# A Mamba layer and a mixture of experts on one core: the projections to u one step later in the order of the steps, x's transposes spread, and ScalarE's silus at other places

## The chip, the cores and the metric

The kernel runs on one core of one Trainium2 chip. The time is the device time of one execution in microseconds (us). Before the change three runs took 2978.29, 2984.97 and 2987.96 us; the median is 2984.97 us. The execution that was profiled took 2986.94 us, and its trace spans 2985.2 us from the first to the last instruction.

## The reference

The input is x of shape (8, 512, 512): 8 sequences of 512 tokens with 512 features, all in 32-bit floats.

1. The attention part is a Mamba block. `xn = rmsnorm(x)`, `xs, res = split(xn @ W_in)` with 1024 channels each, `u = silu(causal convolution of xs over 4 tokens)`. From u come `dt_r` (128 features), `B` and `C` (16 states each), and `delta = softplus(dt_r @ W_dt + b_dt)`.
2. The selective scan runs over the 512 tokens, for 1024 channels by 16 states: `h = h * exp(delta * A) + delta * u * B`, and `y = sum over the states of h * C`, plus `u * D`.
3. `out = (y * silu(res)) @ W_out + x`, then `x1 = layernorm(x + out)`.
4. The second part is a mixture of 8 experts (two for each token) and one shared expert, with `silu(x1 @ w1) * (x1 @ w3) @ w2`, and another layernorm.

## The kernel before

The Mamba part takes one sequence of 512 tokens after another (`sequences(body)`, eight bodies written out). Each body has 32 steps, k = 0 to 31. Eight steps are one group of two channel blocks (a block is 128 channels), and a step covers two states of both blocks, so that it has four scans of 128 partitions by 512 tokens. In a step the engines do this:

- GpSimd (POOL) makes the scans' inputs `delta * u * B` in one operation of 128x2048 (L462, two steps ahead), and weighs the odd state of the step before with C (L470) in the 20 of 32 steps that are not in `ODD_ON_DVE`.
- ScalarE (ACT) makes the four decays `exp(delta * A)` (L662), each into one of three PSUM banks (ps2 to ps4). `next_decay(k, j)` makes the decay of the scan that comes three scans later, and it waits until the scan that used the bank has ended. So ScalarE leads VectorE by three scans at most. It also copies a row of C to PSUM (`copy_c`, L670) for VectorE.
- VectorE (DVE) runs the four scans (L957) and weighs the even state (L965), in a step of `ODD_ON_DVE` the odd state too.
- TensorE (PE) adds the weighed states into y by transposing matmuls (L842), 8 for each weighed state.

All other work is cut into jobs, which the table `JOBS_AT` puts into the steps' two halves. A job is (kind, index, which sequence relative to the present one). TensorE fills PSUM bank 6 or 7 (the jobs take the two in turn, `banks_of`), and it waits until the job before it in that bank was taken out. ScalarE or VectorE takes the result out (`consume`): a job of the first half at the end of the same step, a job of the second half in the next step behind the second scan. The kinds are: `xt`, x's transposes of one 128-token tile (TensorE L788, ScalarE L582); `u`, a projection of x to one block (TensorE L795; ScalarE L591 applies the first tap, VectorE L917 the other three); `res` (L795, L614); `dt` and `bc` (L800), `delta` (L803, L605 and L610); `fin`, the transposes of y (L826, VectorE L931), `out`, the product with W_out (L831, VectorE L938 or L941); and for the shared expert of the sequence before `x1t` (L807, L618), `h` (L814, L623), `v` (L814, VectorE L927) and `down` (L818, L820, L632). The result of `down` is stored by ScalarE's queue from the one tile `shared_y` (L640), and the next `down` may be taken out only when the store before it has landed.

ScalarE's order in a step is written by hand in `body`: decay 0, perhaps a copy of C, `consume` of the second half of the step before, decay 1, decay 2, a copy of C, `consume` of the first half, decay 3, and then the larger pieces: `take_y` (L678, at k = 0, 8, 16, 24), the stages of softplus (`clamp_lack` L558, `soft_exp` L541 to L545, `soft_log` L551 and L553), `make_su` (L566), at step 3 the squares of x. Last come the silus: `silu_res` of the first half of the channels at step 0, `silu_u` of its first half and `silu_res` of the second at step 16, `silu_u` of the second half and `silu_h` at step 19. A silu needs another table than the decays, so each of these three places has two table loads, one ahead of the silus and one behind them (L760). ScalarE, like every engine, works in the order written.

The eighth sequence has no successor, so it has no `u`, `dt` or `xt`. Behind the eight sequences comes the mixture of experts, which the change does not touch.

Of the kernel before, what the change touches and what calls it, by code (L numbers as in the profile page):

```python
# [16 lines left out]
GB = BLK // 2  # L17
# [39 lines left out]
    19: ((("out", 0, 0),), (("dt_begin", 0, 1),)),  # L57
    20: ((("bc_begin", 0, 1),), (("dt", 0, 1),)),
    21: ((("bc", 0, 1),), (("delta", 0, 1),)),
    22: ((("delta", 1, 1),), (("out", 1, 0),)),  # L60
    23: ((("out", 2, 0),), ()),
    24: ((("out", 3, 0),), (("v", 0, -1),)),
    25: ((("res", 0, 1),), ()),
    26: ((("fin", 4, 0), ("fin", 5, 0)), (("v", 1, -1),)),
    27: ((("res", 1, 1),), ()),
# [19 lines left out]
EXP_AT = {5: (2, 0), 12: (3, 0), 22: (0, 1), 30: (1, 1)}  # L85
LN_AT = {6: (2, 0), 13: (3, 0), 23: (0, 1), 31: (1, 1)}
LACK_AT = {7: (2, 0), 14: (3, 0), 24: (0, 1), 1: (1, 0)}
CLAMP_AT = {8: (2, 0), 15: (3, 0), 25: (0, 1), 2: (1, 0)}
DELTA_AT = {9: (2, 0), 16: (3, 0), 26: (0, 1), 3: (1, 0)}
DU_AT = {10: (2, 0), 17: (3, 0), 27: (0, 1), 4: (1, 0)}  # L90
# [92 lines left out]
def mamba(nc, t, counters):  # L183
    ctx = ExitStack()
    with ctx:
# [318 lines left out]
        def _(act):  # L504
# [197 lines left out]
            def body(b, past, last):  # L702
# [8 lines left out]
                for k in range(STEPS):  # L711
# [42 lines left out]
                    if k in SILU_RES_AT and not (first and k == 0):
                        silu_res(b, SILU_RES_AT[k])
                    if k == SILU_H_AT and past:
                        silu_h(b - 1)
                    if (k in SILU_U_AT and not last or k in SILU_RES_AT and not (first and k == 0) or first and k == GB + 1
                            or k == SILU_H_AT and past):
# [904 lines left out]
```

## Time and profile before

| | before |
|---|---|
| median of 3 runs | 2984.97 us |
| lowest, highest | 2978.29, 2987.96 us |
| profiled execution | 2986.94 us |
| its span | 2985.2 us |
| PE, DVE, ACT, POOL busy | 81%, 68%, 58%, 67% of the span |
| mean granted TensorE clock | 0.911 |

The shares are over the whole span, of which the last 830.60 us are the mixture of experts, where VectorE, ScalarE and GpSimd have little to do. What matters for the change is the time of one sequence's 32 steps, and within it the idle time of the engine that goes through without a pause.

### The profile page before, as it was taken

How to read it: one execution, taken by the hardware profiler on the slowest of the kernel's cores; microseconds unless marked ns; L12 is line 12 of the kernel's file. 1: busy time of each engine (PE TensorE's matmuls, PEld its weight loads, DVE VectorE, ACT ScalarE, POOL GpSimd, SP SyncE). 2: the span in 40 equal slices, each digit the busy share in tenths (PEclk: the TensorE clock that was granted, in tenths of full speed). 3: DMA queues.
4: the chain of work that ended last, by engine and by line, in shares of the span. 5: the costliest groups of instructions: out<-in, count | busy, mean ns of one | idle time of the engine just before them, and what ended most of it. 6: DMA issues, size and time to landing. Idle time of an engine off the chain costs nothing. (4 is left out here: it accounts for less than half of the span.)

```text
span 2985.2 us, 31042 instructions
## 1 busy us (share of the span) xinstructions
PE 2409.1 (81%) x9769; PEld 1441.7 (48%) x9769; DVE 2023.4 (68%) x2349; ACT 1725.5 (58%) x2702; POOL 1990.2 (67%) x750
## 2 busy tenths in 40 slices
...
...
GB/s 120 158 159 147 177 174 152 160 162 181 150 178 162 157 153 183 174 147 186 160 165 156 164 175 163 169 159 179 128 160 234 67 64 64 68 67 64 64 134 295
DMA packets 188606, 446.48 MB, mean 150 GB/s; under 512 B 21784, under 2 KB 21912, under 8 KB 187160
## 3 DMA queue, kind: packets, MB, share of 16 engines
...
## 5 line engine op out<-in xcount | busy, mean ns | idle before, releaser
L957 DVE TENSOR_TENSOR_SCAN v<-ps,v 128x512 f32<-128x512 f32 x1024 | 1198.1, 1206 | 128.6 <-ACT ps L662 125.3
L462 POOL TENSOR_TENSOR v<-du,b_bc 128x2048 f32<-128x2048 f32 x256 | 1160.6, 4542 | 123.0 <-PE ps L842 108.5
L662 ACT ACTIVATE ps<-delta,a_neg 128x512 f32<-128x512 f32 x1024 | 693.1, 691 | 361.9 <-DVE v L957 359.8
L795 PE MATMUL ps<-xn_t,w_in 128*128 128x512 f32 x1024 | 524.4, 661 | 180.6 <-DVE u L917 116.3
L842 PEld LDWEIGHTS ps<-ident,v 128*128 128x128 f32 x4096 | 489.9, 146 | 205.0 <-issue 136.2
L842 PE MATMUL ps<-ident,v 128*128 128x128 f32 x4096 | 541.0, 282 | 52.6 <-POOL v L470 44.8
L470 POOL TENSOR_TENSOR v<-v,c_bc 128x1024 f32<-128x1024 f32 x160 | 378.7, 2367 | 106.7 <-DVE v L957 106.7
...
L965 DVE TENSOR_TENSOR v<-v,ps 128x1024 f32<-128x1024 f32 x352 | 420.5, 1194 | 20.1 <-ACT ps L670 20.0
L795 PEld LDWEIGHTS ps<-xn_t,w_in 128*128 128x128 f32 x1024 | 207.4, 213 | 427.2 <-issue 232.5
L1294 PE MATMUL moe_ps<-w,xt 128*128 (+1 forms) x1200 | 373.3, 465 | 1.8 <-ACT xt L1383 1.5
L1294 PEld LDWEIGHTS moe_ps<-w,xt 128*128 128x128 f32 x1200 | 225.0, 193 | 117.0 <-issue 6.2
L1527 DVE TENSOR_TENSOR gated<-moe_ps,act_h 128x352 f32<-128x352 f32 x75 | 39.3, 524 | 348.2 <-ACT act_h L1389 348.2
L670 ACT ACTIVATE ps<-c_bc 128x512 f32<-128x512 f32 x352 | 211.3, 600 | 110.5 <-DVE v L965 103.3
L831 PE MATMUL ps<-w_out,sres 128*128 128x512 f32 x512 | 239.1, 612 | 12.0 <-DVE acc L941 9.5
L917 DVE SCALAR_TENSOR_TENSOR u<-ps,conv_w,u 128x511 f32<-128x511 f32 (+2 forms) x192 | 143.7, 749 | 150.7 <-ACT u L591 146.1
L1389 ACT ACTIVATE act_h<-moe_ps 128x352 f32<-128x352 f32 x75 | 34.8, 464 | 348.8 <-PE moe_ps L1294 348.8
L1308 PE MATMUL moe_ps<-w,gt 128*128 (+3 forms) x450 | 206.8, 595 | 1.8 <-DVE gt L1536 1.8
L814 PE MATMUL ps<-x_in,w_f 128*128 128x512 f32 x336 | 164.1, 634 | 22.0 <-DVE sres L931 22.0
L831 PEld LDWEIGHTS ps<-w_out,sres 128*128 128x128 f32 x512 | 96.5, 199 | 116.8 <-issue 98.4
L1535 DVE COPY gt<-moe_ps 128x256 f32<-128x256 f32 x75 | 31.8, 424 | 168.2 <-PE moe_ps L1300 168.2
L1414 ACT ACTIVATE y<-moe_ps 128x512 f32<-128x512 f32 x71 | 42.4, 597 | 142.2 <-PE moe_ps L1308 142.2
...
## 6 DMA issues: line engine op xcount, KB each, us to landing
...
c_bc<-bc_rows_dram SPq DMA_DIRECT2D x512, 256.0 KB, 3.7
w_in<-w_in_dram SPq DMA_DIRECT2D x128, 256.0 KB, 2.9
...
```

The costliest lines, as they stand in the source:

```text
L462: pool.tensor_tensor(v[:, k % RING_V], du[:, GW * g:GW * (g + 1)].unsqueeze(2).to_broadcast(each), b_bc[:, k % RING_BC].unsqueeze(1).to_br ...
L470: pool.tensor_tensor(h, h, c_bc[:, k % RING_BC, 1].unsqueeze(1).to_broadcast([P, GW, L]), ALU.mult).then_inc(odd_weighed, 1)
L662: act.activation(da_ps[s % RING_DA][:], delta[:, blk], ACT.Exp, scale=a_neg[:, blk, state:state + 1]).then_inc(da_made, 1)
L670: act.activation(c_ps[:], c_bc[:, k % RING_BC, n], ACT.Copy).then_inc(c_copied, 1)
L795: last = pe.matmul(bank[:], w_in[:, n % W_RING, c], xn_t[:, c, :], start=c == 0, stop=c == KC - 1)
L814: last = pe.matmul(bank[:], w_f[:, n % F_RING, c], x1_t[:, c], start=c == 0, stop=c == KC - 1)
L831: last = pe.matmul(bank[:], sres[:, g * GB + j, tt * P:(tt + 1) * P], w_out[:, g * GB + j], start=j == 0, stop=j == GB - 1)
L842: return pe.matmul(y_ps[tt // 2][:, (tt % 2 * GW + j) * P:(tt % 2 * GW + j + 1) * P], src[:, tt * P:(tt + 1) * P], ident[:], is_transpose= ...
L957: dve.tensor_tensor_scan(h, da_ps[s % RING_DA][:], h, 0.0, ALU.mult, ALU.add).then_inc(scanned, 1)
L965: dve.tensor_tensor(h, h, c_ps[:].unsqueeze(1).to_broadcast([P, GW, L]), ALU.mult).then_inc(weighed, 1)
L1294: last_mm = pe.matmul(out[:, 0:HID], xt[:, 0, c], w13[:, e, c, lo:lo + HID], start=c == 0, stop=c == KC - 1)
L1308: last_mm = pe.matmul(y_ps[:], gt[0:hi - lo, n], w2[0:hi - lo, e, n], start=n == 0, stop=n == len(HC) - 1)
```

## The change

The table `JOBS_AT` is written anew. `u` 0 to 7 move from steps 11 to 18 (second half) to steps 12 to 19. `fin` 0 to 3, `h`, `out` 0, `dt`, `bc`, `delta` 0 and 1 and `out` 1 move one step later too, and with them the stages of softplus of channel group 3 and of the next sequence's group 0 (`EXP_AT`, `LN_AT`, `LACK_AT`, `CLAMP_AT`, `DELTA_AT`, `DU_AT`), the store of x1, the loads behind it and the last layernorms. `SKIP_AT` (`make_su`), `take_y` and `ODD_ON_DVE` stay. The four `xt` jobs, which stood in pairs in 9 (second half) and 10 (first), stand alone in four halves, 9 second to 11 first. `x1t` follows half a step later. `delta` 4 moves from the first half of step 4 to the second half of step 3. Between steps 23 and 27, `out` 3, `res` 0 and 1, `fin` 4 and 5 and `v` 0 and 1 change places.

The silus are issued by a new function `silus`, at one of three places in a step: 0 behind the first `consume`, 1 behind decay 1, 2 at the end. `silu_res` of the first half goes to (step 1, place 2), the pair of step 16 to (17, 0), the pair of step 19 to (20, 1).

```diff
-    9: ((("res", 7, 0),), (("xt", 0, 1), ("xt", 1, 1))),
-    10: ((("xt", 2, 1), ("xt", 3, 1)), (("x1t", 0, -1), ("x1t", 1, -1))),
-    11: ((("x1t", 2, -1), ("x1t", 3, -1)), (("u", 0, 1),)),
-    12: ((("fin", 0, 0),), (("u", 1, 1),)),
+    9: ((("res", 7, 0),), (("xt", 0, 1),)),
+    10: ((("xt", 1, 1),), (("xt", 2, 1),)),
+    11: ((("xt", 3, 1),), (("x1t", 0, -1), ("x1t", 1, -1))),
+    12: ((("x1t", 2, -1), ("x1t", 3, -1)), (("u", 0, 1),)),
+    13: ((("fin", 0, 0),), (("u", 1, 1),)),
...
-SILU_U_AT = {16: 0, 19: 1}
-SILU_RES_AT = {0: 0, 16: 1}
+
+SILU_U_AT = {(17, 0): 0, (20, 1): 1}
+SILU_RES_AT = {(1, 2): 0, (17, 0): 1}
+SILU_H_AT = (20, 1)
...
-LAYERNORM_AT = {7: (0, 1), 9: (2, 3)}
-SILU_H_AT = 19
+LAYERNORM_AT = {7: (0, 1), 11: (2, 3)}
...
+            def silus(b, k, place, past, last):
+                at = k, place
+                u_now, res_now = at in SILU_U_AT and not last, at in SILU_RES_AT and not (past == 0 and SILU_RES_AT[at] == 0)
+                if u_now:
+                    silu_u(b + 1, SILU_U_AT[at])
+                if res_now:
+                    silu_res(b, SILU_RES_AT[at])
+                if at == SILU_H_AT and past:
+                    silu_h(b - 1)
+                if u_now or res_now or at == SILU_H_AT and past:
+                    act.preload_act_table_set(EXP_LN)
...
+                    silus(b, k, 0, past, last)
                     next_decay(k, 1)
+                    silus(b, k, 1, past, last)
```

ScalarE around steps 0 and 1 of a sequence from the third on, before: `y_t<-ps0` is `take_y` at the end of step 0, the DMA above it stores the third `down`, `shared_y<-ps7` takes out the fourth.

```order
L678 ACTIVATE y_t<-ps1 128x512
L532 ACT_TABLE_LOAD
L532 ACTIVATE sres<-sres 128x2048
L760 ACT_TABLE_LOAD
L662 ACTIVATE ps3<-delta,a_neg 128x512
L632 ACTIVATE shared_y<-ps7 128x512
L662 ACTIVATE ps4<-delta,a_neg 128x512
L640 DMA out_dram<-shared_y 128x512
L662 ACTIVATE ps2<-delta,a_neg 128x512
L670 ACTIVATE ps5<-c_bc 128x512
```

The same place after:

```order
L679 ACTIVATE y_t<-ps1 128x512
L663 ACTIVATE ps3<-delta,a_neg 128x512
L633 ACTIVATE shared_y<-ps7 128x512
L663 ACTIVATE ps4<-delta,a_neg 128x512
L641 DMA out_dram<-shared_y 128x512
L663 ACTIVATE ps2<-delta,a_neg 128x512
L671 ACTIVATE ps5<-c_bc 128x512
L663 ACTIVATE ps3<-delta,a_neg 128x512
L533 ACT_TABLE_LOAD
L533 ACTIVATE sres<-sres 128x2048
L691 ACT_TABLE_LOAD
L663 ACTIVATE ps4<-delta,a_neg 128x512
```

The silu of `res` with its two loads went from ahead of step 1's decays and `shared_y` to behind them; behind it now stands step 2's first decay.

ScalarE around steps 16 to 18, before: `small_rows` is the last part of `h` 2 in step 16, `u<-ps6` a first tap, `su` is `make_su` at the end of step 17.

```order
L627 ACTIVATE small_rows<-ps7 8x512
L662 ACTIVATE ps3<-delta,a_neg 128x512
L678 ACTIVATE y_t<-ps1 128x512
L528 ACT_TABLE_LOAD
L528 ACTIVATE u<-u 128x2048
L532 ACTIVATE sres<-sres 128x2048
L760 ACT_TABLE_LOAD
L662 ACTIVATE ps4<-delta,a_neg 128x512
L591 ACTIVATE u<-ps6,conv_b,conv_w 128x512
L662 ACTIVATE ps2<-delta,a_neg 128x512
```

The same place after:

```order
L679 ACTIVATE y_t<-ps1 128x512
L559 ACTIVATE soft_ln<-soft_ln 128x1024
L663 ACTIVATE ps4<-delta,a_neg 128x512
L592 ACTIVATE u<-ps6,conv_b,conv_w 128x512
L529 ACT_TABLE_LOAD
L529 ACTIVATE u<-u 128x2048
L533 ACTIVATE sres<-sres 128x2048
L691 ACT_TABLE_LOAD
L663 ACTIVATE ps2<-delta,a_neg 128x512
L663 ACTIVATE ps3<-delta,a_neg 128x512
L671 ACTIVATE ps5<-c_bc 128x512
L624 ACTIVATE gated_t<-ps7 96x512
```

The first tap of one `u` now stands ahead of the silus instead of behind them, and the clamp of softplus (L559) ahead of that tap. Behind the silus stand decays 1 and 2 of step 17, a copy of C and `h` 2, and only in step 18 the next tap.

TensorE in steps 26 and 27, before: `y_t` are the transposes of `fin` 4 and 5, `w_f` the product of `v` 1, ps6 and ps7 the two banks of the jobs.

```order
L826 MATMUL ps7<-ident,y_t 128x128 x4
L826 MATMUL ps6<-ident,y_t 128x128 x4
L842 MATMUL ps0<-ident,v 128x128 x4
L842 MATMUL ps1<-ident,v 128x128 x4
L814 MATMUL ps7<-x_in,w_f 128x512 x4
```

The same place after:

```order
L803 MATMUL ps7<-xn_t,w_in 128x512 x4
L850 MATMUL ps0<-ident,v 128x128 x4
L850 MATMUL ps1<-ident,v 128x128 x4
L834 MATMUL ps6<-ident,y_t 128x128 x4
L834 MATMUL ps7<-ident,y_t 128x128 x4
L850 MATMUL ps0<-ident,v 128x128 x4
L850 MATMUL ps1<-ident,v 128x128 x4
L822 MATMUL ps6<-x_in,w_f 128x512 x4
```

In both, `v` 1 is filled into the bank of `fin` 4. Before, `fin` 4 and 5 were jobs of step 26's first half and `v` 1 of its second, after they are step 26's second and step 27's first.

## Rows read from the trace of the kernel before

**Rows 1.** The page's part 1, and VectorE's largest group of part 5.

```profile
PE 2409.1 (81%) x9769; PEld 1441.7 (48%) x9769; DVE 2023.4 (68%) x2349; ACT 1725.5 (58%) x2702; POOL 1990.2 (67%) x750
...
L957 DVE TENSOR_TENSOR_SCAN v<-ps,v 128x512 f32<-128x512 f32 x1024 | 1198.1, 1206 | 128.6 <-ACT ps L662 125.3
```

**Rows 2.** Busy time of PE, PEld, DVE, ACT, POOL, clock, DMA, by stretches.

```profile
866.70:1132.90 266.20, 221.12 (x938) 130.84 (x937) 226.44 (x224) 196.56 (x306) 230.68 (x74) 0.93 0.50 165
...
2154.40:2985.00 830.60, 670.58 (x2438) 408.39 (x2436) 221.45 (x583) 156.45 (x270) 146.58 (x161) 0.89 0.32 115
```

**Rows 3.** VectorE's waits, 602.4 to 1923.5 us: total, times, longest.

```profile
DVE u L917 <- ACT u L591: 85.3, 40, 7.9
DVE v L957 <- ACT ps L662: 60.4, 35, 3.1
DVE acc L941 <- PE ps L831: 14.3, 9, 3.2
DVE gated_t L927 <- PE ps L814: 13.6, 5, 3.7
```

**Rows 4.** Timeline, fourth sequence, steps 10 to 13: start, us, instruction, idle before.

```profile
958.71 2.34 DVE L957 TENSOR_TENSOR_SCAN v<-ps,v 128x512 f32<-128x512 f32 x2 [1.22 <-ACT ps L662]
...
962.51 1.22 DVE L957 TENSOR_TENSOR_SCAN v<-ps,v 128x512 f32<-128x512 f32 x1 [1.46 <-ACT ps L662]
...
966.37 3.70 PE L795 MATMUL ps<-xn_t,w_in 128*128 128x512 f32 x8 [0.70 <-ACT x_in L618]
...
970.92 2.32 DVE L917 SCALAR_TENSOR_TENSOR u<-ps,conv_w,u 128x511 f32<-128x511 f32 x3 [2.71 <-ACT u L591]
...
981.80 2.31 DVE L917 SCALAR_TENSOR_TENSOR u<-ps,conv_w,u 128x511 f32<-128x511 f32 x3 [2.37 <-ACT u L591]
```

**Rows 5.** Timeline, fourth sequence, the silus of step 16.

```profile
1019.57 1.28 ACT L528 ACT_TABLE_LOAD   x1
...
1025.89 0.69 ACT L662 ACTIVATE ps<-delta,a_neg 128x512 f32<-128x512 f32 x1
...
1027.31 2.31 DVE L917 SCALAR_TENSOR_TENSOR u<-ps,conv_w,u 128x511 f32<-128x511 f32 x3 [7.89 <-ACT u L591]
...
1033.66 1.32 ACT L566 ACTIVATE su<-u,skip 128x512 f32<-128x512 f32 x2
```

**Rows 6.** Timeline, fifth sequence, the silus of step 19.

```profile
1313.24 3.62 PE L800 MATMUL ps<-u,w_xp 128*32 128x512 f32 x8
...
1319.51 4.56 DVE L957 TENSOR_TENSOR_SCAN v<-ps,v 128x512 f32<-128x512 f32 x4 [2.40 <-ACT ps L662]
```

**Rows 7.** Timeline, fourth sequence, steps 26 and 27.

```profile
1098.59 5.15 PE L814 MATMUL ps<-x_in,w_f 128*128 128x512 f32 x8 [3.66 <-DVE sres L931]
...
1103.77 0.69 DVE L927 TENSOR_TENSOR gated_t<-ps,gated_t 128x512 f32<-128x512 f32 x1 [2.40 <-PE ps L814]
```

**Rows 8.** Timeline, fourth sequence, steps 4 and 5.

```profile
911.22 2.08 PE L803 MATMUL ps<-dt_r,w_dt 128*128 128x512 f32 x2 [3.72 <-ACT delta L610]
...
919.64 0.69 DVE L941 TENSOR_TENSOR acc<-ps,acc 128x512 f32<-128x512 f32 x1 [3.24 <-PE ps L831]
```

**Rows 9.** ScalarE's timeline, fifth sequence, step 1.

```profile
1142.18 0.34 ACTq L640 DMA_DIRECT2D out_dram<-shared_y  x1
...
1143.82 1.28 ACT L532 ACT_TABLE_LOAD   x1
...
1148.33 0.69 ACT L662 ACTIVATE ps<-delta,a_neg 128x512 f32<-128x512 f32 x1
```

**Rows 10.** Timeline, fourth sequence, VectorE behind step 0's silu.

```profile
882.89 1.22 DVE L957 TENSOR_TENSOR_SCAN v<-ps,v 128x512 f32<-128x512 f32 x1 [2.53 <-ACT ps L662]
```

**Rows 11.** The stores of `shared_y`, 1140 to 1152 us.

```profile
DMA to landing us min/median/max: 3.6/5.2/6.7
```

**Rows 12.** Busy time and clock of steps 21 to 26, columns as in rows 2.

```profile
1059.40:1099.00 39.60, 35.94 (x167) 21.57 (x166) 39.54 (x39) 32.67 (x51) 39.34 (x12) 0.99 0.50 167
```

**Rows 13.** Timeline, fourth sequence, GpSimd's inputs for step 23.

```profile
1061.97 4.54 POOL L462 TENSOR_TENSOR v<-du,b_bc 128x2048 f32<-128x2048 f32 x1
```

More of the change, by code:

```diff
@@ L40 @@
     2: ((("out", 4, -1),), ()),
-    3: ((("out", 5, -1),), ()),
-    4: ((("delta", 4, 0), ("out", 6, -1)), (("delta", 5, 0),)),
+    3: ((("out", 5, -1),), (("delta", 4, 0),)),
+    4: ((("out", 6, -1),), (("delta", 5, 0),)),
     5: ((("out", 7, -1),), ()),
@@ L46 @@
     8: ((("res", 6, 0),), (("delta", 6, 0), ("delta", 7, 0))),
[10 rows of a table removed]
[L57 to L65, printed above, removed]
+    9: ((("res", 7, 0),), (("xt", 0, 1),)),
[3 more added lines that the diff above has]
+    13: ((("fin", 0, 0),), (("u", 1, 1),)),
+    14: ((("fin", 1, 0),), (("u", 2, 1),)),
+    15: ((("h", 0, -1),), (("u", 3, 1),)),
+    16: ((("h", 1, -1),), (("u", 4, 1),)),
+    17: ((("h", 2, -1),), (("u", 5, 1),)),
+    18: ((("fin", 2, 0),), (("u", 6, 1),)),
+    19: ((("fin", 3, 0),), (("u", 7, 1),)),
+    20: ((("out", 0, 0),), (("dt_begin", 0, 1),)),
+    21: ((("bc_begin", 0, 1),), (("dt", 0, 1),)),
+    22: ((("bc", 0, 1),), (("delta", 0, 1),)),
+    23: ((("delta", 1, 1),), (("out", 1, 0),)),
+    24: ((("out", 2, 0),), (("out", 3, 0),)),
+    25: ((("res", 0, 1),), (("v", 0, -1),)),
+    26: ((("res", 1, 1),), (("fin", 4, 0), ("fin", 5, 0))),
+    27: ((("v", 1, -1),), ()),
     28: ((("res", 2, 1),), (("delta", 2, 1),)),
@@ L70 @@
 }
-LAST_AT = {14: (("h", 0, -1),), 15: (("h", 1, -1),), 16: (("h", 2, -1),), 20: (("v", 0, -1),), 21: (("v", 1, -1),), 22: (("v", 2, -1),),
+LAST_AT = {14: (("h", 0, -1),), 15: (("h", 1, -1),), 16: (("h", 2, -1),), 21: (("v", 0, -1),), 22: (("v", 1, -1),), 23: (("v", 2, -1),),
            25: (("down", 0, -1),), 27: (("down", 1, -1),), 28: (("down", 2, -1),), 29: (("down", 3, -1),)}
@@ L78 @@
 LOAD_X_AT, SQUARE_AT, X_ROOT_AT, SCALE_AT = 1, 3, 4, 6
-SILU_U_AT = {16: 0, 19: 1}
-SILU_RES_AT = {0: 0, 16: 1}
+SILU_U_AT = {(17, 0): 0, (20, 1): 1}
+SILU_RES_AT = {(1, 2): 0, (17, 0): 1}
+SILU_H_AT = (20, 1)
 EXP_LN = "natural_log_exp_and_others"
 SKIP_AT = {3: (1, 0), 13: (2, 0), 17: (3, 0), 26: (0, 1)}
[L85 to L90, printed above, removed]
-MEANS_AT, LN_ROOT_AT = 6, 6
-LAYERNORM_AT = {7: (0, 1), 9: (2, 3)}
-SILU_H_AT = 19
-LOAD_F_AT = {8: (0, 1, 2), 15: (3,), 16: (4,), 17: (5,)}
-STORE_LOGITS_AT = 18
-STORE_X1_AT, LOAD_RE_AT, STORE_BC_AT = 11, 15, 22
+EXP_AT = {5: (2, 0), 13: (3, 0), 23: (0, 1), 30: (1, 1)}
+LN_AT = {6: (2, 0), 14: (3, 0), 24: (0, 1), 31: (1, 1)}
+LACK_AT = {7: (2, 0), 15: (3, 0), 25: (0, 1), 1: (1, 0)}
+CLAMP_AT = {8: (2, 0), 16: (3, 0), 26: (0, 1), 2: (1, 0)}
+DELTA_AT = {9: (2, 0), 17: (3, 0), 27: (0, 1), 3: (1, 0)}
+DU_AT = {10: (2, 0), 18: (3, 0), 28: (0, 1), 4: (1, 0)}
+MEANS_AT, LN_ROOT_AT = 6, 6
+LAYERNORM_AT = {7: (0, 1), 11: (2, 3)}
+LOAD_F_AT = {8: (0, 1, 2), 16: (3,), 17: (4,), 18: (5,)}
+STORE_LOGITS_AT = 19
+STORE_X1_AT, LOAD_RE_AT, STORE_BC_AT = 12, 16, 23
 NTOK = NB * L
@@ L749, in body @@
                                 scale(b + 1, i)
-                        if k in SILU_U_AT:
-                            silu_u(b + 1, SILU_U_AT[k])
                     if first and k == GB + 1:
                         silu_res(0, 0)
[L754 to L759, printed above, removed]
                         act.preload_act_table_set(EXP_LN)
+                    silus(b, k, 2, past, last)
                     for i in LAYERNORM_AT.get(k, ()) if not first else ():
```

6 rows, old and new, of the table JOBS_AT are left out of this document.

## The prediction
> **What bounds the kernel now.** I read the page's busy shares and largest groups first, then the stretches, VectorE's waits, and the timeline of one sequence. The page [rows 1] shows no engine above 81%, and a share of TensorE counts pipelined matmuls. What sets the pace stands in the groups: the 1024 scans are 1198.1 us of VectorE, and of the 128.6 us of idle time before them 125.3 us were ended by ScalarE's decays. The last 830.60 us are the mixture of experts, where VectorE is busy 221.45 us; the change doesn't reach it [rows 2]. The fourth sequence takes 266.20 us, with VectorE busy 226.44, GpSimd 230.68 and ScalarE 196.56 us [rows 2]. So VectorE stands still for some 40 us in a sequence, and GpSimd for 35. VectorE's waits over the five sequences from the third to the seventh name the cause [rows 3]: 85.3 us for the first tap of `u` (17.1 us a sequence), 60.4 us for decays (12.1), 14.3 us for `out` (2.9), 13.6 us for `v` (2.7). VectorE never waits for GpSimd there. I take VectorE's order as the path, add its waits, and check at the end that GpSimd can follow. TensorE matters where a job's fill is late.
>
> **The change part by part**, for one sequence of those five. No instruction is added or removed: three pairs of table loads stay three, and every job has its matmuls and its operations. What can change is which wait is covered.
>
> *x's transposes, and u one step later (steps 10 to 16).* Before, ScalarE copies two tiles of x at a time, and VectorE waits for decays, 1.22 us at the end of step 10 and 1.46 us in step 11 [rows 4]. With one tile per half step a decay comes after every 1.1 us of copies; I take both waits as gone, 2.7 us. The first `u` doesn't come off as well. Its fill starts when ScalarE has taken `x1t` out, at 966.37 us [rows 4]. Now `x1t` 2 and 3 are taken out at the end of step 12 behind two layernorms and all copies; following ScalarE's order from the decay at 953.3 us, which doesn't change, 12 decays of 0.63, four tiles of x of 1.1, three copies of C of 0.57, the layernorms' 1.5 and three `x1t` of 0.6 make 17 us (durations of the same answer's rows), the fill starts at 970.6 us and the tap 3.7 us later, while VectorE, with steps 11 and 12 nearly free of waits, is there at 971.2 us. It waits 4.05 us instead of 2.71. Next, `soft_exp` moves along with the step but `make_su` of 1.32 us [rows 5] stays at step 13, so both now stand ahead of the same tap: 2.37 us [rows 4] become 3.55. The tap behind `soft_log` loses `make_su` and gets the weighing of an odd state as cover: 2.50 becomes about 0.95. Sum of these three: 7.6 us before, 8.55 after.
>
> *The silus at (17, 0).* From the first load to the next decay they take 1025.89 - 1019.57 = 6.32 us [rows 5], and the tap behind them costs VectorE 7.89 us [rows 5]. After, the tap goes first, so its three taps, two scans and a weighing (about 5.6 us) run beside the silus. But `take_y` and the clamp, about 1.1 us each, now stand ahead of that tap: counted from the step's start decay 3 of step 16 ends at 0.8 us, and with take-out, clamp, decay 0 and first tap VectorE goes on at 4.25, where it was ready at 2.3: a wait of 1.95 us. Behind the silus wait decay 1, decay 2, a copy of C, `h` 2, decay 3, `make_su` and then the tap of `u` 5. The block runs from 4.15 to 10.5 us; VectorE's next scan starts at 11.2 instead of 9.9 (1.3 us), and the pieces behind decay 1 (0.6 + 0.6 + 1.1 + 0.7 + 1.3 + 0.6 + 0.8) bring the tap's result to 16.7 where VectorE is ready at 13.45 (3.25 us). Small waits at the further taps (17.1 in all, less 7.6 and 7.89, leaves 1.6 for four) stay. So 7.9 us become 1.95 + 1.3 + 3.25 = 6.5: a gain of 1.4.
>
> *The silus at (20, 1).* VectorE waits 2.40 us for a decay [rows 6]. After, the block begins one decay later in the step, and the load needs no result; the silu itself needs the last taps, 2.3 us later. The last tap, a weighing, two scans and `out` 0 cover all but 0.4 us. Gain 2.0. But TensorE has three w_xp products of 3.62 us [rows 6] in a row from the moment `out` 0 is taken, with two sums of 1.04 between; their end isn't moved by this. VectorE arrives earlier, so ScalarE waits for `bc`: 0.65 us for a decay, and 1.35 us for the copy of C in step 24, which stands behind `soft_exp` there. That gives the 2.0 back.
>
> *v 1 in step 27.* `v` 1 can be filled only when `fin` 4 has left its bank, and is wanted after two scans: 2.40 us [rows 7], 2.7 on average [rows 3]. Its fill took 5.15 us there, a product of the same size for `u` 3.70 [rows 4]. After, the fill has the rest of step 27, two scans and a weighing more. Gain 2.7.
>
> *delta 4 half a step earlier.* ScalarE took it out behind three decays and a copy; TensorE stood still for 3.72 us, and the two matmuls after it took 2.08 us [rows 8] where the clock was down, until VectorE waited 3.24 us for `out` 7 [rows 8]. After, ScalarE takes it out 1.7 us earlier and TensorE's pause is 2.1 us. I take this wait as gone, 2.2 us on average [rows 3]; if the clock still falls, 0.7.
>
> *silu of res at (1, 2).* This is the part that costs. Before, the block (4.51 us from its load) ended at 1148.33 us [rows 9], VectorE waited 2.53 us for that decay [rows 10], and only then the last `shared_y` was taken out. It needs the landing of the store issued at 1142.18 [rows 9], and the longest landing of that stretch is 6.7 us [rows 11]: 1148.9, so the silus hid it. Now ScalarE stands at that wait without the silus, decay 1 and `fin` 7 come nearly as late as before (0.2 us less in step 1), and then 4.5 us of silus follow. VectorE has four scans and a weighing as cover but needs the copy of C behind them: a new wait of 2.1 us in step 2. Net +1.9 us.
>
> The Trainium skill's "DMA: Bandwidth & Descriptors", section "Queues, rings and completion order", says that a DMA engine takes turns between the queues that have work. By that the small store should land nearly as fast as elsewhere; the 6.7 us [rows 11] speak against it here. The result it would give is a rival below.
>
> The sum: -2.7 (decays in 10, 11) + 0.95 (three taps) - 1.4 (17 and 18) - 2.0 + 2.0 - 2.7 (v) - 2.2 (out 7) + 1.9 = -6.1 us. Five sequences: -31. The second has the same without the store, since it has no `down` yet: there the silus save 1.6 us instead of costing 1.9, about -10 with its longer wait for `v`. The first has neither `out` 7, `v` nor `down`: -2. The last has no `u` and runs partly at GpSimd's pace: 0, bounds -3 and +3. Together -43 us. 2986.94 - 43 = 2944; the profiled execution lay 2 us above the median of 2984.97, so 2942 as a median.
>
> *The bounds.* For the taps, which I followed: each may come out better by the 0.95 or worse by 1.5 us if a fill begins after a long pause and takes 5.15 us [rows 7] instead of 3.70 [rows 4]. For (17, 0): from no wait at all (-5) to the whole block exposed again behind the tap (+1.8). For (1, 2): from -1.6 to +4.5 + 1.9.
>
> **The rivals.**
> 1. *GpSimd becomes the bound.* In steps 21 to 26 it is busy 39.34 of 39.60 us, VectorE 39.54 [rows 12]. Its inputs for step 23 are ready at 1066.5 us [rows 13], 4 us before VectorE wants them. If VectorE arrives earlier there, GpSimd can't follow and what is saved from step 17 on (1.4 + 2.7) and part of the rest is lost: -2 us a sequence, 2970. Against it: it waits 30 us in a sequence, most for VectorE, and its softplus pieces move along.
> 2. *The store lands early.* If it lands after 3.6 us, the shortest of that stretch [rows 11], ScalarE's silus begin 3 us earlier and step 1 gives 2.5 us and step 2 costs 0.9: -1.6 instead of +1.9, in six sequences 21 us, 2921. Against it: the same loads of B, C and x are under way.
> 3. *The waits only move.* ScalarE's backlog behind the block in step 17 pushes its copies and decays so that VectorE finds the next late thing; 2978 to 2992.
> 4. *Slower: the blocks find VectorE's lead spent.* ScalarE leads by three scans. If at (17, 0) and (1, 2) VectorE is already waiting for what stands behind the block, all of it is exposed: 4.5 us in step 2 in place of 2.1 and as much again behind the late store, 6.3 in place of 4.55 in steps 17 and 18, and 5.1 us in place of 0.4 at (20, 1). That is 4.6 + 1.8 + 4.7 = 11 us in six sequences, 66 us: 3008. It decides where the cover (5.6 us at 17) falls under some 2 us. For it: three places are now in mid step. Against: the scans' order gives the cover.
>
> **How the numbers follow.** Forecast 0.52, GpSimd 0.15, early store 0.10, waits only move 0.09, slower 0.14. What a measurement of this kernel can tell from no change is about 0.3%, 9 us: faster means under 2976, slower over 2994. Faster holds the forecast, the first two rivals (0.77), less 0.01 for the tail of GpSimd's case: 0.76. Within: 0.10, the third rival and that tail. Slower: 0.14. The forecast's own range is 2925 to 2962; the range of 8 in 10 reaches from 2920 over GpSimd's case to 2986.
>
> **What would show it.** Right: the wait of VectorE for `v` gone; for `out` nearly gone, with no fall of the clock in step 5; the wait for taps near 16.6 us a sequence, its longest 4 us instead of 7.9; ScalarE waiting 3 to 5 us a sequence for the landing of `shared_y`; a new wait for copies of C in step 2. Wrong: VectorE waiting for GpSimd's inputs; no wait for the store; a decay behind (17, 0) or (20, 1) that costs 4 us or more.

## The result, and the profile after the change

The changed kernel takes 2964.52 us as the median of four runs (2961.82 to 2965.84); the kernel before took 2983.61 us in four, the three from above and one of 2982.25 us. The ratio is 0.9939, with a 95% interval of 0.9924 to 0.9954: 19 us faster, where the forecast was 2942, 43 us under the median of 2984.97 it was made from. The direction held. The size did not: the time lies above the forecast's own range of 2925 to 2962 us and inside the wider one of 8 in 10, up to 2986. The profiled execution took 2964.35 us.

The page of the changed kernel answers [rows 1]: busy time of each engine, and the scans.

```profile
PE 2414.7 (82%) x9769; PEld 1454.1 (49%) x9769; DVE 2024.2 (68%) x2349; ACT 1720.3 (58%) x2702; POOL 1990.3 (67%) x750
...
L965 DVE TENSOR_TENSOR_SCAN v<-ps,v 128x512 f32<-128x512 f32 x1024 | 1200.1, 1206 | 118.6 <-ACT ps L663 99.8
```

The work is the same. What ScalarE's decays end of the idle time before the scans fell from 125.3 us to 99.8, but the whole idle time only from 128.6 to 118.6: another engine ends the rest now. The stretches of the fourth sequence and of the mixture of experts answer [rows 2]:

```profile
852.20:1114.30 262.10, 220.59 (x938) 132.35 (x937) 226.62 (x224) 195.88 (x306) 230.44 (x74) 0.93 0.52 167
2133.20:2962.40 829.20, 668.16 (x2437) 406.66 (x2436) 221.33 (x582) 156.51 (x270) 146.75 (x161) 0.89 0.33 115
```

And VectorE's waits from the third to the seventh sequence (total us, times, longest) answer [rows 3]:

```profile
DVE u L925 <- ACT u L592: 62.3, 40, 3.6
DVE v L965 <- ACT ps L663: 42.7, 35, 3.9
DVE v L973 <- ACT ps L671: 25.2, 20, 1.9
DVE sres L939 <- PE ps L834: 15.3, 5, 4.0
DVE v L965 <- POOL v L463: 9.8, 5, 3.1
DVE acc L946 <- PE ps L839: 6.7, 5, 1.3
DVE gated_t L935 <- PE ps L822: 6.0, 5, 1.2
DVE acc L949 <- PE ps L839: 0.2, 1, 0.2
```

The taps' wait is 62.3 us instead of 85.3, decays 42.7 instead of 60.4, `v` 6.0 instead of 13.6, and `out` (L949, which was L941) 0.2 instead of 14.3. In return there are `fin` 7 behind the late store (15.3), GpSimd's inputs (9.8, nothing before), and a second kind of `out` (L946, 6.7). The copies of C (L671) stand at 25.2.

The first scan of each step (L957 before, L965 after) gives the steps' lengths. Summed over groups of steps, as means of the third to seventh sequences, in us, beside what the prediction's terms add up to:

| steps | before | after | measured | predicted |
|---|---|---|---|---|
| 0 to 2 | 27.38 | 29.82 | +2.4 | +1.9 |
| 3 to 9 | 52.20 | 50.28 | -1.9 | -2.2 |
| 10 to 22 | 121.95 | 116.63 | -5.3 | -5.15 |
| 23 to 27 | 37.46 | 38.94 | +1.5 | -0.7 |
| 28 to 31 | 25.22 | 25.23 | 0 | 0 |
| sum | 264.2 | 260.9 | -3.3 | -6.15 |

(10 to 22 holds -2.7, +0.95, -1.4 and -2.0; 23 to 27 holds +2.0 and -2.7.) The five sequences gave 16.5 us instead of 31. The first gave 1.6 (2), the second 7.9 (10), and the eighth lost 5.9 (0). With 1.2 us less ahead of the first scan and 1.3 less behind the last, that is 22.6 us, the difference of the two spans.

So three places are to be explained: steps 23 to 27, steps 0 to 2, and the eighth sequence. TensorE's timeline of the changed kernel, fourth sequence, steps 24 to 26, shows the first (start, us, instruction):

```profile
1056.00 3.60 PE L839 MATMUL ps<-w_out,sres 128*128 128x512 f32 x8
1059.44 1.04 PE L850 MATMUL ps<-ident,v 128*128 128x128 f32 x8
1060.31 3.60 PE L839 MATMUL ps<-w_out,sres 128*128 128x512 f32 x8
1063.75 1.91 PE L850 MATMUL ps<-ident,v 128*128 128x128 f32 x16
1065.49 3.60 PE L839 MATMUL ps<-w_out,sres 128*128 128x512 f32 x8
1068.93 3.60 PE L803 MATMUL ps<-xn_t,w_in 128*128 128x512 f32 x8
...
1074.11 3.60 PE L822 MATMUL ps<-x_in,w_f 128*128 128x512 f32 x8
...
1078.42 3.60 PE L803 MATMUL ps<-xn_t,w_in 128*128 128x512 f32 x8
```

Six products of 3.60 us (`out` 1 to 3, `res` 0, `v` 0, `res` 1) with the sums of y between them, and no gap. VectorE gets `out` 3 and `v` 0 late, and so does GpSimd get back its `v` buffer from the sums (L850), as their timelines show:

```profile
1069.13 0.69 DVE L946 SCALAR_TENSOR_TENSOR acc<-acc,ps 128x512 f32<-128x512 f32 x1 [1.33 <-PE ps L839]
...
1077.75 0.69 DVE L935 TENSOR_TENSOR gated_t<-ps,gated_t 128x512 f32<-128x512 f32 x1 [1.19 <-PE ps L822]
```

```profile
1078.73 4.54 POOL L463 TENSOR_TENSOR v<-du,b_bc 128x2048 f32<-128x2048 f32 x1 [4.42 <-PE ps L850]
```

The stretches (columns as above) give steps 24 to 26 of before, and then of the changed kernel:

```profile
1077.40:1099.10 21.70, 18.04 (x92) 11.95 (x90) 21.68 (x23) 16.54 (x26) 21.70 (x7) 0.98 0.50 164
```

```profile
1056.20:1081.80 25.60, 25.60 (x96) 13.94 (x95) 21.92 (x23) 18.85 (x28) 20.19 (x6) 1.00 0.45 146
```

Before, VectorE and GpSimd were busy all of the time and TensorE 18.04 of 21.70 us. After, TensorE is busy 25.60 of 25.60 us, at a granted clock of 1.00, and the two others wait. VectorE's own work in the three steps is the same but for 0.2 us.

Steps 0 and 1 of the fifth sequence on ScalarE, with the copies of `down` to `shared_y` and their stores:

```profile
1113.23 0.34 ACTq L641 DMA_DIRECT2D out_dram<-shared_y  x1
...
1117.73 0.60 ACT L633 ACTIVATE shared_y<-ps 128x512 f32<-128x512 f32 x1 [2.02 <-DMA out_dram<-shared_y]
...
1124.57 0.34 ACTq L641 DMA_DIRECT2D out_dram<-shared_y  x1
...
1131.32 0.60 ACT L633 ACTIVATE shared_y<-ps 128x512 f32<-128x512 f32 x1 [4.54 <-DMA out_dram<-shared_y]
...
1134.26 1.28 ACT L533 ACT_TABLE_LOAD   x1
```

The last wait was forecast: the landing takes 1131.32 - 1124.57 = 6.75 us, as long as the longest of [rows 11], and the silus follow behind it. The first was not: a store issued at 1113.23 lands 4.5 us later, and ScalarE waits 2.02 us. Of before the same row reads:

```profile
1135.34 0.60 ACT L632 ACTIVATE shared_y<-ps 128x512 f32<-128x512 f32 x1 [0.98 <-DMA out_dram<-shared_y]
```

SP's queue of the changed kernel shows a load of B issued beside that store:

```profile
1113.05 0.32 SPq L329 DMA_DIRECT2D b_bc<-bc_rows_dram  x1
```

That is 1.3 us ahead of step 0's first scan, at 1114.33. Before, the load of B nearest to that point left 4.7 us ahead of it (1128.29, scan at 1132.98). A load of B waits for GpSimd's inputs to have used its buffer, and GpSimd had lost 4.4 us to the sums.

### The profile page after: what moved, and what is told of

It reads as the page before. It is cut to its first block and busy times, and to the rows that moved or that the text cites. A ratio compares the mean times of both kernels' runs of the same rounds, so it can differ in the third digit from the quotient of the medians.

```text
span 2962.6 us, 31042 instructions
## 1 busy us (share of the span) xinstructions
PE 2414.7 (82%) x9769; PEld 1454.1 (49%) x9769; DVE 2024.2 (68%) x2349; ACT 1720.3 (58%) x2702; POOL 1990.3 (67%) x750
## 5 line engine op out<-in xcount | busy, mean ns | idle before, releaser
L965 DVE TENSOR_TENSOR_SCAN v<-ps,v 128x512 f32<-128x512 f32 x1024 | 1200.1, 1206 | 118.6 <-ACT ps L663 99.8
L803 PE MATMUL ps<-xn_t,w_in 128*128 128x512 f32 x1024 | 533.7, 671 | 151.2 <-DVE u L925 95.6
L850 PE MATMUL ps<-ident,v 128*128 128x128 f32 x4096 | 555.9, 285 | 85.0 <-POOL v L471 83.0
L850 PEld LDWEIGHTS ps<-ident,v 128*128 128x128 f32 x4096 | 499.2, 148 | 236.4 <-issue 136.8
L671 ACT ACTIVATE ps<-c_bc 128x512 f32<-128x512 f32 x352 | 211.1, 600 | 94.7 <-DVE v L973 86.3
L822 PE MATMUL ps<-x_in,w_f 128*128 128x512 f32 x336 | 153.9, 601 | 3.4 <-ACT sres L615 2.5
```

Source lines behind the costliest of these rows:

```text
L671: act.activation(c_ps[:], c_bc[:, k % RING_BC, n], ACT.Copy).then_inc(c_copied, 1)
L803: last = pe.matmul(bank[:], w_in[:, n % W_RING, c], xn_t[:, c, :], start=c == 0, stop=c == KC - 1)
L822: last = pe.matmul(bank[:], w_f[:, n % F_RING, c], x1_t[:, c], start=c == 0, stop=c == KC - 1)
L850: return pe.matmul(y_ps[tt // 2][:, (tt % 2 * GW + j) * P:(tt % 2 * GW + j + 1) * P], src[:, tt * P:(tt + 1) * P], ident[:], is_transpose= ...
L965: dve.tensor_tensor_scan(h, da_ps[s % RING_DA][:], h, 0.0, ALU.mult, ALU.add).then_inc(scanned, 1)
```

## The experiments

Twelve kernels ran, each in three rounds against the kernel before, in groups of four with a shared median of before: 2984.58, 2984.32 and 2983.91 us. Intervals are of 95%. Differences "to the change" are to 2964.52 us.

### TensorE's crowd in steps 24 to 27 undone

```diff
-    24: ((("out", 2, 0),), (("out", 3, 0),)),
-    25: ((("res", 0, 1),), (("v", 0, -1),)),
-    26: ((("res", 1, 1),), (("fin", 4, 0), ("fin", 5, 0))),
-    27: ((("v", 1, -1),), ()),
+    24: ((("out", 2, 0),), ()),
+    25: ((("out", 3, 0),), (("v", 0, -1),)),
+    26: ((("res", 0, 1),), (("fin", 4, 0), ("fin", 5, 0))),
+    27: ((("v", 1, -1),), (("res", 1, 1),)),
```

> The changed kernel with out 3, res 0 and res 1 half a step or a step later (25 first, 26 first, 27 second), so that steps 23 to 26 hold fewer products. Theory P (TensorE is the bound of steps 23 to 26 after the change: 33.00 busy of 33.00 us): VectorE's waits for out 3 (1.33 us) and for v 0 (1.19 us) in each middle sequence go, 2 to 2.5 us a sequence, 15 to 20 us in all, to about 2947. Rival (the steps are long because of ScalarE's order behind soft_exp, or GpSimd): the waits stay under another name, 2962 to 2966.

It took 2946.29 us (ratio 0.9866, 0.9849 to 0.9882): 18 us less than the change. Its steps 24 to 26 in the view of stretches:

```profile
1047.80:1070.60 22.80, 22.80 (x94) 13.01 (x93) 21.64 (x23) 18.58 (x28) 20.91 (x6) 1.00 0.43 144
```

TensorE is still busy throughout, but with one product less, and the stretch is 2.8 us shorter. Steps 23 to 27 take 36.20 us, 1.3 less than before the change, where 0.7 less was forecast. Step 0 falls too, from 10.03 to 8.45 us: ScalarE no longer waits for the first landing, and the load of B leaves 3.0 us ahead of the fifth sequence's first scan (1101.17, scan at 1104.18) instead of 1.3. Over the whole kernel ScalarE's idle time ahead of `shared_y`, in the answers for that tile, after and then here:

```profile
  DMA out_dram<-shared_y: 42.0, 12
```

```profile
  DMA out_dram<-shared_y: 29.7, 6
```

Six waits instead of twelve. In the kernel before it was 6.7 us in nine. So the crowd cost 2.7 us a sequence in place and 1.6 us in step 0, less 1.0 that comes back as a wait for `v` 2 in step 30. This is the largest part of the miss. The eighth sequence gets nothing from the edit: its steps 23 to 27 grow from 37.36 to 39.34 us.

### silu of res back at (0, 2)

```diff
-SILU_RES_AT = {(1, 2): 0, (17, 0): 1}
+SILU_RES_AT = {(0, 2): 0, (17, 0): 1}
```

> The changed kernel with the first silu of res back at the end of step 0. Theory S (the store's landing was hidden behind the silus at step 0, so their move only adds): the new wait of 1.7 us for C in step 2 and part of that for fin 7 in step 1 go, a wait of 2.5 us for a decay in step 1 comes back; six sequences gain 1.5 to 2 us each and the second loses 1.6: 8 to 10 us faster than the changed kernel, about 2955. Rival (the move is worth its place): 5 to 15 us slower than the changed kernel.

2954.32 us (0.9898, 0.9882 to 0.9915), 10 us less than the change. VectorE, fifth sequence, steps 0 and 1:

```profile
1124.75 1.22 DVE L965 TENSOR_TENSOR_SCAN v<-ps,v 128x512 f32<-128x512 f32 x1 [2.53 <-ACT ps L663]
```

The wait of [rows 10] is back, to the hundredth, and the silus run again while the store is under way. Steps 0 to 2 take 28.41 us instead of 29.82. The move cost 1.4 us a sequence there; 1.9 had been forecast.

### The pair of (17, 0) back at (16, 2)

```diff
-SILU_U_AT = {(17, 0): 0, (20, 1): 1}
-SILU_RES_AT = {(1, 2): 0, (17, 0): 1}
+SILU_U_AT = {(16, 2): 0, (20, 1): 1}
+SILU_RES_AT = {(1, 2): 0, (16, 2): 1}
```

> The changed kernel with the silus of (17, 0) at the end of step 16, behind take_y and the clamp. Theory from the prediction: placing them behind the first tap is worth the cover of three taps and two scans; put back, the tap of step 17 waits 8 to 9 us instead of 1.75, while the 1.3 and 3.2 us behind go: 1.5 to 3 us a sequence slower, 2975 to 2985 in all. Rival (the block only moves its wait): within 4 us of the changed kernel.

2993.78 us (1.0034, 1.002 to 1.0048), 29 us more than the change and outside of what was expected. The tap's wait of [rows 5] is back:

```profile
1020.11 2.31 DVE L925 SCALAR_TENSOR_TENSOR u<-ps,conv_w,u 128x511 f32<-128x511 f32 x3 [8.20 <-ACT u L592]
...
1029.86 2.31 DVE L925 SCALAR_TENSOR_TENSOR u<-ps,conv_w,u 128x511 f32<-128x511 f32 x3 [1.83 <-ACT u L592]
```

The changed kernel has here:

```profile
1001.98 2.32 DVE L925 SCALAR_TENSOR_TENSOR u<-ps,conv_w,u 128x511 f32<-128x511 f32 x3 [1.75 <-ACT u L592]
...
1009.02 2.34 DVE L965 TENSOR_TENSOR_SCAN v<-ps,v 128x512 f32<-128x512 f32 x2 [1.34 <-ACT ps L663]
...
1014.58 2.32 DVE L925 SCALAR_TENSOR_TENSOR u<-ps,conv_w,u 128x511 f32<-128x511 f32 x3 [3.23 <-ACT u L592]
```

10.03 against 6.32 us, 3.7 a sequence. With 0.9 us more in steps 23 to 27 and 0.2 less elsewhere the five sequences lose 4.3 us each, and the two first 2.7 and 3.8 us. Without this one move of the silus the change would have been a small loss (1.0034). With the taps one step later the old place is worse than it was in the old order: 8.20 and 1.83 us at the two taps, where the kernel before had 7.89 and 0.47 in the same sequence.

### delta 4 half a step earlier, alone in the kernel before

```diff
-    3: ((("out", 5, -1),), ()),
-    4: ((("delta", 4, 0), ("out", 6, -1)), (("delta", 5, 0),)),
+    3: ((("out", 5, -1),), (("delta", 4, 0),)),
+    4: ((("out", 6, -1),), (("delta", 5, 0),)),
```

> The kernel before with delta 4 in the second half of step 3 and nothing else. Theory: the wait for out 7 in step 5 (14.3 us over five sequences) goes, the clock doesn't fall in step 5: 2 us a sequence, 10 to 14 us in all, about 2971. Rival (the wait went in the changed kernel because other jobs moved too): no change, 2980 to 2986.

2973.47 us (0.9962, 0.9948 to 0.9976). A sequence is 2.1 us shorter, of which step 5 gives all (9.37 to 7.24). TensorE's two matmuls for `delta` 5, which had 3.72 us of standstill ahead of them and took 2.08 us [rows 8], and then a stretch from there on (columns as in [rows 2]):

```profile
901.51 1.86 PE L803 MATMUL ps<-dt_r,w_dt 128*128 128x512 f32 x2 [1.98 <-ACT delta L610]
```

```profile
901.76:905.17 3.41, 3.41 (x11) 2.28 (x11) 3.38 (x5) 3.19 (x6) 3.41 (x2) 0.50 0.22 76
```

The standstill is 1.98 us instead of 3.72, as the prediction had it. But the granted clock falls all the same, to 0.50 from 901.76 to 905.17 us, which is 3.4 us against 6.8 before (910.40 to 917.23); the same two matmuls for `delta` 4 took 1.02 us at the full clock. The wait for `out` 7 goes although the clock falls.

### make_su of group 2 in step 12

```diff
-SKIP_AT = {3: (1, 0), 13: (2, 0), 17: (3, 0), 26: (0, 1)}
+SKIP_AT = {3: (1, 0), 12: (2, 0), 17: (3, 0), 26: (0, 1)}
```

> The changed kernel, with make_su of group 2 one step earlier (step 12 instead of 13), so that only soft_exp stands ahead of the tap for which VectorE waits 3.59 us in step 14. Theory A (the tap's wait is ScalarE's queue, as the prediction added it up): ScalarE stood 2.05 us idle for the fill of u 0 at the end of step 12, and the 1.3 us of make_su fit in there; step 14 falls from 12.1 to 10.8 us, six sequences give 8 us, about 2957 us. Rival B (the time moves to the next late thing): step 13 or 15 grows by as much, 2963 to 2966 us.

2955.35 us (0.9905, 0.9888 to 0.9921), 9 us less than the change. The wait in step 14 is 2.37 instead of 3.59 us:

```profile
966.49 2.31 DVE L925 SCALAR_TENSOR_TENSOR u<-ps,conv_w,u 128x511 f32<-128x511 f32 x3 [2.37 <-ACT u L592]
```

The prediction had priced make_su ahead of that tap at 1.2 us (2.37 to 3.55); taking it away gives 1.22. Steps 13 and 15 don't grow (10.76 and 9.73 us), so the wait did not move on to them.

### GpSimd's du of group 2 in step 13

```diff
-DU_AT = {10: (2, 0), 18: (3, 0), 28: (0, 1), 4: (1, 0)}
+DU_AT = {13: (2, 0), 18: (3, 0), 28: (0, 1), 4: (1, 0)}
```

> The changed kernel, with GpSimd's product du of group 2 (2.36 us) in step 13 instead of 10, so that the inputs for which VectorE waits 3.13 us in step 12 are ready that much earlier; the group is first used by the inputs of step 16. Theory P (the wait for GpSimd stands where the prediction had the wait for the tap of u 0; that tap is bound by ScalarE's order and TensorE's fill): the wait in step 12 falls to about 0.8 us and the one for the tap of u 0 grows from 2.5 to about 4 us; 0 to -1 us a sequence, 2959 to 2965 us. Rival Q (GpSimd's lateness is a loss of its own): the sum falls by 2.3 us a sequence, 2950 to 2953 us.

2959.02 us (0.9915, 0.9898 to 0.9931), 5.5 us less. In the changed kernel VectorE stands in step 12:

```profile
955.73 2.34 DVE L965 TENSOR_TENSOR_SCAN v<-ps,v 128x512 f32<-128x512 f32 x2 [3.13 <-POOL v L463]
```

Here that wait is gone, and the tap of `u` 0 behind it waits longer, 3.46 us instead of 2.47:

```profile
956.93 2.32 DVE L925 SCALAR_TENSOR_TENSOR u<-ps,conv_w,u 128x511 f32<-128x511 f32 x3 [3.46 <-ACT u L592]
```

Over the five sequences the wait for GpSimd falls from 9.8 to 0.6 us and the taps' grows from 62.3 to 70.1: of 9.2 us 1.4 stay. That is theory P. The sequence is 0.8 us shorter; the first sequence alone gave 2.5.

### The four x transposes in pairs again

```diff
-    9: ((("res", 7, 0),), (("xt", 0, 1),)),
-    10: ((("xt", 1, 1),), (("xt", 2, 1),)),
-    11: ((("xt", 3, 1),), (("x1t", 0, -1), ("x1t", 1, -1))),
+    9: ((("res", 7, 0),), (("xt", 0, 1), ("xt", 1, 1))),
+    10: ((("xt", 2, 1), ("xt", 3, 1)), ()),
+    11: ((), (("x1t", 0, -1), ("x1t", 1, -1))),
```

> The changed kernel, with x's transposes in pairs again (two in the second half of step 9, two in the first half of step 10) and all else as changed. Theory D (the prediction's first term: one tile per half step takes away two waits for decays, 2.7 us a sequence): steps 10 and 11 grow by 2 to 2.7 us in seven sequences, 2978 to 2984 us. Rival G (VectorE waits for GpSimd's inputs behind step 11 anyway, 3.13 us in step 12): the decays' waits come back and the one for GpSimd shrinks by as much, 2961 to 2968 us.

2970.3 us (0.9955, 0.9939 to 0.9972), 5.8 us more than the change: between the two, nearer the rival.

```profile
947.07 1.22 DVE L965 TENSOR_TENSOR_SCAN v<-ps,v 128x512 f32<-128x512 f32 x1 [1.46 <-ACT ps L663]
...
956.48 2.34 DVE L965 TENSOR_TENSOR_SCAN v<-ps,v 128x512 f32<-128x512 f32 x2 [0.36 <-POOL v L463]
```

The 1.46 us of [rows 4] are back, and the 3.13 us for GpSimd have become 0.36. Steps 10 to 16 grow by 1.0 us, not 2.7.

### The silus of (20, 1) at (20, 2)

```diff
-SILU_U_AT = {(17, 0): 0, (20, 1): 1}
+SILU_U_AT = {(17, 0): 0, (20, 2): 1}
-SILU_H_AT = (20, 1)
+SILU_H_AT = (20, 2)
```

> The changed kernel, with the silus of (20, 1) one decay later, at the end of step 20 as all silus stood before. Theory H (the prediction's term of 2.0 us): VectorE waits 2 to 2.4 us for a decay behind the block instead of 0.4; what it then arrives later takes back the 0.44 and 1.16 us of waits in steps 23 and 24, so 0.5 to 1 us a sequence stay, 2968 to 2972 us. Rival C (steps 24 to 26 are paced by TensorE's products, whenever VectorE arrives): the later arrival is absorbed there, 2963 to 2966 us.

2965.88 us (0.9938, 0.9922 to 0.9955), no difference to the change.

```profile
1045.13 4.57 DVE L965 TENSOR_TENSOR_SCAN v<-ps,v 128x512 f32<-128x512 f32 x4 [2.40 <-ACT ps L663]
```

The 2.40 us of [rows 6] stand here again (0.36 in the changed kernel), and steps 17 to 22 are 2.2 us longer. Steps 23 to 27 are 2.0 us shorter. What is gained at (20, 1) is lost on TensorE's products, which end when they end.

### The third store of down cut to 16 rows

```diff
+                        rows = 16 if i == 2 else P
-                        act.dma_start(t["out"][bass.ds(at, P), :], shared_y[:]).then_inc(shared_stored, 16)
+                        act.dma_start(t["out"][bass.ds(at, rows), :], shared_y[0:rows]).then_inc(shared_stored, 16)
+                        if i == 3:
+                            more = snap(act, (b0 + d) * L + 2 * P + 16)
+                            act.dma_start(t["out"][bass.ds(more, P - 16), :], shared_y[16:P]).then_inc(rest_stored, 16)
...
```

This kernel leaves out the shared expert's result for 112 rows of the third tile: they are stored with the fourth tile's values. The bytes stored stay the same; the larger part of them leaves later. (The lines with the second semaphore are not shown.)

> The changed kernel, with the store of the third tile of down cut to its first 16 rows; the other 112 rows are stored with the fourth tile, from whose values they are taken, so that a part of the shared expert's result is left out. Theory T (ScalarE's wait for the landing of the stores is what makes steps 0 and 1 late, and the landing depends on the store's own 128 rows): the landing is 1.5 to 3 us earlier, the waits before fin 7 in step 1 and for the copy of C in step 2 shrink, and the kernel takes 2946 to 2956 us. Rival U (the small store queues behind the loads of B, C and x and lands as late with 16 rows): the landing stays at 5 to 7 us and the time at 2961 to 2966 us.

It took 2954.48 us (0.9903, 0.9886 to 0.9919), 10 us less. ScalarE in the fifth sequence:

```profile
1120.17 0.34 ACTq L644 DMA_DIRECT2D out_dram<-shared_y  x1
...
1125.26 0.60 ACT L635 ACTIVATE shared_y<-ps 128x512 f32<-128x512 f32 x1 [2.89 <-DMA out_dram<-shared_y]
```

Landing takes 5.1 us instead of 6.75. Step 1 falls from 9.92 to 7.63 us and step 2 grows from 9.87 to 10.29. So the landing is what makes steps 1 and 2 late, as theory T has it; but an eighth of the rows takes off only a quarter of the time, and the larger share of a landing is not the store's own size. The times of the DMA packets in the two traces show where it goes. A store of `shared_y` with little beside it, as the fourth sequence's at 856.22 us, has its first packet 0.85 us after the issue and its last done after 1.67. The store at 1124.57 us has its first after 3.27 us and its last done after 6.29. With 16 rows these are 3.05 and 4.65 us. In the third to seventh sequences the first packet comes after 3.27 to 3.91 us with 128 rows and after 3.05 to 3.24 with 16. So over 2 us of the delay stand ahead of the first packet and are there with few rows too; what fewer rows shorten is mostly the part behind it.

### The last sequence's table moved along

```diff
-LAST_AT = {14: (("h", 0, -1),), 15: (("h", 1, -1),), 16: (("h", 2, -1),), 21: (("v", 0, -1),), 22: (("v", 1, -1),), 23: (("v", 2, -1),),
-           25: (("down", 0, -1),), 27: (("down", 1, -1),), 28: (("down", 2, -1),), 29: (("down", 3, -1),)}
+LAST_AT = {15: (("h", 0, -1),), 16: (("h", 1, -1),), 17: (("h", 2, -1),), 21: (("v", 0, -1),), 22: (("v", 1, -1),), 23: (("v", 2, -1),),
+           26: (("down", 0, -1),), 27: (("down", 1, -1),), 28: (("down", 2, -1),), 29: (("down", 3, -1),)}
```

> The changed kernel, with the last sequence's own table moved along: h 0 to h 2 in steps 15, 16, 17 (were 14, 15, 16, where h 0 and fin 1 now fall on one half step) and down 0 in step 26 (was 25, right behind out 3). Theory L (the eighth sequence lost 6 us because the job table moved and its own table only in part): steps 14 and 25 of the last sequence, 10.5 and 8.6 us, fall to about 7 each, and the kernel to about 2959 us, less if GpSimd paces the stretch behind step 12. Rival G (GpSimd's inputs pace it, whatever the jobs): the waits for fin go, waits for GpSimd's inputs stand there instead, and the time stays at 2963 to 2966 us.

The change had moved `v` 0 to 2 of this table by a step and left `h` and `down` where they stood. It took 2963.28 us (0.9931, 0.9914 to 0.9947): no difference to the change, as rival G has it. Step 14 falls by 3.7 us, but step 20 grows by 3.9, where VectorE waits 6.4 us for `out` 0. Of the changed kernel TensorE shows in that place:

```profile
2052.03 1.97 PE L850 MATMUL ps<-ident,v 128*128 128x128 f32 x8 [4.57 <-POOL v L471]
2053.79 4.14 PE L839 MATMUL ps<-w_out,sres 128*128 128x512 f32 x8
```

`out` 0 stands in TensorE's queue behind a sum that waits for the odd state which GpSimd weighs. The two kernels' steps 10 to 22 of the eighth sequence, before the change and then after it:

```profile
1999.53:2095.40 95.87, 68.77 (x329) 48.41 (x328) 80.58 (x76) 68.47 (x100) 95.71 (x31) 0.86 0.53 172
```

```profile
1973.60:2070.95 97.35, 67.22 (x318) 49.10 (x316) 79.92 (x74) 69.11 (x100) 97.19 (x31) 0.83 0.51 170
```

GpSimd is busy in all but 0.16 us of both, so it is the pace there. With the table moved along the same steps take 98.74 us, 1.4 more, while steps 23 to 27 fall from 37.36 to 35.70.

### Versions that combine

> Three edits of the changed kernel together: out 3, res 0 and res 1 each half a step or a step later (25, 26, 27), silu of res at (0, 2), make_su of group 2 in step 12. Alone they gave 18, 10 and 9 us. If they act on different waits (steps 25 and 26; step 2; step 14): 2927 us. If the first two share the wait for the landing of shared_y in steps 0 and 1: 2931 to 2937 us.

2933.14 us (0.9828, 0.9812 to 0.9845). Alone the three edits gave 18, 10 and 9 us, which adds up to 37; in one kernel they give 31. Part of that is shared in steps 0 to 2, which give 2.7 us a sequence where the three alone gave 1.6, 1.4 and 0.4.

> The same three edits, and du of group 2 in step 13 (alone 5 us) and down 0 of the last sequence in step 26. make_su in step 12 already took 1.7 us off the wait for GpSimd in step 12, so that du gives 0 to 3 us here; the last sequence gives 2 to 4. 2921 to 2930 us if the edits add, within 3 us of the kernel without these two if GpSimd's queue only moves the wait.

2923.76 us (0.9793, 0.9775 to 0.981), 60 us less than the kernel before and 41 less than the change: the two further edits give 9 us, of which 4 in the eighth sequence. VectorE's waits in its third to seventh sequences:

```profile
DVE u L925 <- ACT u L592: 71.3, 40, 4.9
DVE v L965 <- ACT ps L663: 44.5, 35, 2.7
DVE v L973 <- ACT ps L671: 14.1, 15, 1.9
...
DVE sres L939 <- PE ps L834: 1.8, 2, 1.3
```

No wait for GpSimd and next to none for `fin` 7 are left. The taps, which stand behind ScalarE's queue, are now more than half of all.

## Why the prediction was right and wrong

*x's transposes, and the three taps: the sum right, two parts not.* Decays were forecast at -2.7 us and are worth 1.0 (the transposes in pairs), since VectorE comes to step 12 before GpSimd's inputs. The tap of `u` 0 was forecast at 4.05 us and waits 2.47, because the 3.13 us for GpSimd stand ahead of it. With that wait out of the way it is 3.46. The second and third tap were forecast at 3.55 and 0.95 and are 3.59 and 0.67. The statement that GpSimd follows was wrong for one step: the first rival was right about the mechanism and put it in step 23. The taps together wait 62.3 / 5 = 12.5 us a sequence, where the prediction expected 16.6. Its own terms for the taps add up to 15.35; the 16.6 counts the decay's 1.3 us among them. The fill of `u` 0 began at 956.09 us, 103.9 us into the sequence, just where the prediction had it (970.6 with the sequence from 866.7), though its durations add up to 970.3.

*(17, 0) right.* Forecast 1.95, 1.3 and 3.25 us; the rows above have 1.75, 1.34 and 3.23.

*(20, 1) right, with its taking back.* Forecast 0.4 us, then 0.65 and 1.35; the waits are 0.36, 0.44 and 1.16 us. Put back, it changes nothing.

*v 1 in step 27: the step that failed.* The wait for `v` 1 is gone, as forecast. But the term of -2.7 priced the five steps by that job alone. What comes ahead of them moved on by a whole step, `out` 3 by half a one, while `res` 0 stayed in step 25 and `res` 1 came from step 27 to 26. I had counted the three products of steps 20 to 22 (3.62 us each, [rows 6]) and stopped there. Counted on, the table has `out` 2, `out` 3, `res` 0, `v` 0 and `res` 1 in steps 24 to 26, where it had four products, and `out` 1 of the half step before runs into them too: six times 3.6 us and the sums of y, 25.60 us of TensorE against 21.68 us that VectorE and GpSimd needed for the same steps. So steps 23 to 27 took 1.5 us more where 0.7 less was forecast. The edit that takes the crowd apart gives 2.7 us of it back.

*delta 4: the gain right, its condition not.* Forecast -2.2; -2.1 alone in the kernel before, and `out` 7's wait is gone in the changed one (0.2 us in all). The prediction wanted the clock not to fall for that, and gave 0.7 us if it did. It did fall: the granted clock of the changed kernel is 0.50 from 897.76 to 901.17 us, 3.4 us instead of 6.8. That the whole wait went nonetheless was not worked out; in that part the figure is luck.

*silu of res at (1, 2): size a little off.* Forecast +1.9, measured 1.4, with the landing of 6.75 us and a wait of 1.71 us for the copy of C instead of 2.1. The second rival, an early landing, fell. What this term didn't have is step 0: late sums held GpSimd 4.4 us, its load of B then left beside the store of the tile before, and ScalarE waited 2.02 instead of 0.98 us. This chain is read from rows; that it starts with TensorE's crowd is shown by the edit that ends both.

The Trainium skill's "DMA: Bandwidth & Descriptors", section "Queues, rings and completion order", has a DMA engine take turns between queues, a packet at a time. From that the prediction expected a small store to land nearly as fast beside loads as elsewhere. It doesn't: 16 rows took 5.1 us and 128 rows 6.75, against 2.0 us for the shortest landing. This refutes the step from the rule to the time, not the rule. What held the first packet back by more than 2 us stays open.

*The last sequence: 0 with bounds of 3, measured +5.9.* I gave it a line and no working. It shares the wait for the store (+2.4 in steps 0 to 2) and has nothing of what pays for it, as it has no `u`. In steps 10 to 22 it is +1.5, with GpSimd busy throughout. In steps 23 to 27 it is +3.0. It has no `res` and no `v` 0 or 1 there, but a crowd of its own: TensorE has `v` 2, `out` 1, 2 and 3 and `down` 0 between 2073.39 and 2094.85 us, and VectorE waits 2.25 us for `out` 3. With `out` 3 and `down` 0 both half a step or a step later, as in the last version, these steps take 33.81 us, less than the 34.32 of the kernel before; with `out` 3 alone moved they take 39.34. That the mended table did not help in steps 10 to 22 is shown; which of GpSimd's operations would have to go wasn't tried.

The third rival said that waits only move. That is true of two terms out of seven, (20, 1) and half of x's transposes. The fourth, slower, needed a block to find no cover; the longest wait for a tap is 3.6 us.
